# Join stage of a graph-attention and mixture-of-experts kernel: turns and gates of a group in a row, scale before slots, late scatter wait, filling products on TensorE

### What does this kernel compute?

```python
x = x + gnn(xn) + mix(xn)                     # the join writes this x1, 6250 x 256
r = layernorm(x)
logits = r @ gate_w + gate_b                  # 16 experts
topk_vals, topk_idx = top_k(logits, 2)
topk_w = softmax(topk_vals)
# expert e: relu(r @ w1[e] + b1[e]) @ w2[e] + b2[e], for the rows that chose e
y = r + sum(topk_w * chosen experts' outputs)
out = x + layernorm(y) * gamma + beta
```

### What was edited?

On TensorE all turns and gates of a group come before the next group's products, and products into a bank that nobody reads stand at three places. On ScalarE the last two tiles of a group are staged within the next group. On VectorE `invert(g + 1)` moves from behind `choose(g)` to the middle of it, and the wait for the scatters moves from before the slots' computation to just before `slot` and `stage_x` are written.

```diff
@@ -1452,6 +1452,11 @@
                                 m = pe.matmul(out_, row2T[:, b, c * P:(c + 1) * P], gate[:, c, :], start=c == 0, stop=c == 1)
                             m.then_inc(gated, 1)
+                        def keep_going(n):
+
+                            for _ in range(n):
+                                pe.matmul(bank[5][:, 0:C], ident[:, :], gamma_bc[:, :], start=True, stop=True)
+
                         pe.wait_ge(preset, 1)
                         def rank(g):
@@ -1467,15 +1472,19 @@
                             for i in range(G):
                                 turn(g, i)
-                                if left > 0 and i + 2 < G:
-                                    mix(g + 1, i + 2)
                                 if i > 0:
                                     gates(g, i - 1)
                             gates(g, G - 1)
+                            if left > 0:
+                                for i in range(2, G):
+                                    mix(g + 1, i)
+                                keep_going(3)
                             if left > 1:
                                 mix(g + 2, 0)
                                 mix(g + 2, 1)
+                            keep_going(4)
                             rank(g)
+                            keep_going(1)
                         for i in range(G):
                             mix(0, i)
@@ -1511,27 +1520,32 @@
                             act.activation(row2[:, i, :], acc_f[:, bass.ds((g * G + i) * ROW, C)], ACT.Identity,
                                            bias=off[:, i:i + 1], scale=rs[:, i:i + 1]).then_inc(row2_ready, 1)
-                        def group(g, more):
+                        SOON, LATER = G // 2, G - 2
+
+                        def group(g, first, more):
                             act.wait_ge(scaled, g + 1)
                             normed(g, 0)
                             normed(g, 1)
                             for i in range(G):
+                                if not first and LATER + i < G:
+                                    stage_(g - 1, (LATER + i,))
                                 if i + 2 < G:
                                     normed(g, i + 2)
                                 act.wait_ge(row2_turned, g * G + i + 1)
                                 act.copy(row2T[:, i % 2, :], bank[2 + i % 2][:, 0:C]).then_inc(row2T_ready, 1)
+                            stage_(g, range(SOON))
                             if more:
                                 root(g + 1)
-                            stage_(g, range(G // 2 + 1))
+                            stage_(g, range(SOON, LATER))
                             act.wait_ge(e_in, g + 1)
                             act.activation(gap[:, :], gap[:, :], ACT.Exp).then_inc(e_out, 1)
-                            stage_(g, range(G // 2 + 1, G))
                         root(0)
-                        group(0, True)
+                        group(0, True, True)
                         with act.Fori(1, GROUPS - 1) as g:
-                            group(g, True)
-                        group(GROUPS - 1, False)
+                            group(g, False, True)
+                        group(GROUPS - 1, False, False)
+                        stage_(GROUPS - 1, range(LATER, G))
                     @block.gpsimd
                     def _(pool):
@@ -1661,11 +1675,8 @@
                                 dve.wait_ge(masked, 2)
                             chosen.done(dve.tensor_tensor(both[:, 0:G, :], one[:, 0, :, :], one[:, 1, :, :], ALU.add))
                             dve.sem_inc(both_ready, 1)
-                            if not starts(g):
-                                for i in range(G):
-                                    dve.wait_ge(sent[i], 32 * g + COUNTED)
-                            for q in range(2):
-                                chosen.go(dve.tensor_copy(stage_x[:, :, q, C], dest[:, :, q]))
+                            if not last_group:
+                                invert(g + 1)
                             dve.wait_ge(ranked, g + 1)
                             chosen.done(dve.tensor_tensor(place[:, :, :], bank[6][:, 0:G * EXPERTS].rearrange("p (i e) -> p i e", e=EXPERTS),
                                                           over(carry[:, :], G), ALU.add))
@@ -1677,18 +1688,24 @@
                                 for q in range(2):
                                     dve.tensor_tensor(slot_f[:, q, G - 1:G], slot_f[:, q, G - 1:G], beyond[:, :], ALU.add).then_inc(masked, 1)
                                 dve.wait_ge(masked, 4)
-                            chosen.done(dve.tensor_copy(slot[:, :, :], slot_f[:, :, :]))
-                            chosen.done(dve.tensor_scalar(dest[:, :, :], dest[:, :, :], float(2 * P * G), None, ALU.add))
-                            dve.sem_inc(meta_ready, 1)
-
                             dve.wait_ge(e_out, g + 1)
                             chosen.done(dve.tensor_scalar(duo[:, 0, :], gap[:, :], 1.0, None, ALU.add))
                             chosen.done(dve.reciprocal(duo[:, 0, :], duo[:, 0, :]))
                             chosen.done(dve.tensor_tensor(duo[:, 1, :], duo[:, 0, :], gap[:, :], ALU.mult))
                             for q in range(2):
                                 chosen.go(dve.tensor_copy(share_f[:, bass.ds(g * G + q * TILES, G)], duo[:, q, :]))
-                            assert chosen.n == CHOICE, chosen.n
-                            chosen.at(chosen.base + CHOICE)
+
+                            if not starts(g):
+                                for i in range(G):
+                                    dve.wait_ge(sent[i], 32 * g + COUNTED)
+                            chosen.go(dve.tensor_copy(slot[:, :, :], slot_f[:, :, :]))
+                            for q in range(2):
+                                chosen.go(dve.tensor_copy(stage_x[:, :, q, C], dest[:, :, q]))
+                            dve.wait_ge(ch_dve, chosen.base + chosen.n)
+                            dve.sem_inc(meta_ready, 1)
+                            chosen.done(dve.tensor_scalar(dest[:, :, :], dest[:, :, :], float(2 * P * G), None, ALU.add))
+                            assert chosen.n == CHOICE + (0 if last_group else INVERT), chosen.n
+                            chosen.at(chosen.base + chosen.n)
                         share_f = share[:, :, :].rearrange("p q t -> p (q t)")
                         sweep(None, 0)
@@ -1699,7 +1716,6 @@
                             sweep(g, g + 1)
                             spread_of(g + 1)
                             choose(g)
-                            invert(g + 1)
                         group(0)
                         with dve.Fori(1, GROUPS - 1) as g:
```

### Where does the old version spend its time?

How to read it: one execution, slowest core, us unless ns; L and a number is a source line. 1 busy time by engine, 2 the same in 40 slices (tenths; PEclk the granted TensorE clock), 3 DMA queues, 4 the chain that set the end, 5 groups by cost and what they waited for, 6 DMA issues and landing times. The chain is left out here.

```text
span 1763.4 us, 34203 instructions
## 1 busy us (share of the span) xinstructions
PE 1489.2 (84%) x9917; PEld 1206.7 (68%) x9917; DVE 821.6 (47%) x2055; ACT 594.0 (34%) x1620; POOL 1002.7 (57%) x1006
## 2 busy tenths in 40 slices
PE   2796988888885899999999976752799999999977
PEld 1663644545443788887787765541699999999966
DVE  5686444444435655655555267762122222222258
ACT  1683322222222333333332126662233233332343
POOL 4364777777777777777777705555233333333212
PEclk8798999999998999999999988875799999999988
DMA  9666666666665544455554544445757567848375
GB/s 318 214 209 190 172 173 176 177 172 175 176 167 152 135 134 134 134 138 138 137 142 131 152 142 143 153 139 126 242 167 245 177 216 253 281 162 270 118 254 183
DMA packets 180095, 313.67 MB, mean 178 GB/s; under 512 B 24342, under 2 KB 119961, under 8 KB 179632
## 3 DMA queue, kind: packets, MB, share of 16 engines
q0 software_dynamic: 51872, 162.28, 32.7%
q1 hardware_dynamic: 125776, 148.21, 26.1%
q10 hardware_dynamic: 2400, 2.62, 0.5%
HBM read 315.57 MB, written 60.78 MB: 213 GB/s over the span
## 5 line engine op out<-in xcount | busy, mean ns | idle before, releaser
L735 POOL DMA_INDIRECT got<-table,idx x627 | 674.5, 1076 | 209.1 <-issue 148.2
L841 PE MATMUL bank<-got,onehot 128*128 128x264 bf16 x1881 | 294.1, 279 | 68.6 <-DMA got<-table,idx 66.3
L890 PE MATMUL bank<-region,kvz 128*128 128x264 bf16 x2352 | 306.6, 276 | 0.0
L841 PEld LDWEIGHTS bank<-got,onehot 128*128 128x128 bf16 x1881 | 172.2, 98 | 156.7 <-DMA got<-table,idx 98.1
L1926 POOL DMA_INDIRECT moe_d<-region,goal x114 | 112.0, 983 | 291.5 <-DVE region L1906 288.0
L890 PEld LDWEIGHTS bank<-region,kvz 128*128 128x128 bf16 x2352 | 227.1, 98 | 28.6
L1881 ACT ACTIVATE region<-bank,b1T 128x128 f32<-128x128 f32 x456 | 130.4, 369 | 335.0 <-PE bank L1837 335.0
L768 ACT CAST kvz<-bank 128x392 bf16<-128x392 f32 x256 | 124.5, 486 | 282.8 <-PE bank L879 282.0
L1906 DVE TENSOR_TENSOR region<-bank,b_bc 128x256 f32<-128x256 f32 x114 | 48.4, 425 | 328.3 <-PE bank L1847 328.3
L850 PE MATMUL bank<-kvz,region 128*128 128x512 f32 x392 | 180.1, 603 | 6.8 <-DVEq L966 6.4
L1556 POOL DMA_INDIRECT slots_x<-region,slot x98 | 97.8, 998 | 108.0 <-ACT region L1508 64.8
(11 more groups left out here) (286 smaller groups left out, 2070.5 us busy)
## 6 DMA issues: line engine op xcount, KB each, us to landing
region<-in_L_ffn_w SPq DMA_DIRECT2D x116, 512.0 KB
kvz<-in_L_ffn_w SPq DMA_DIRECT2D x112, 512.0 KB
region<-slots_x SPq DMA_DIRECT2D x114, 128.5 KB, 3.4
region<-xnT_d SPq DMA_DIRECT2D x98, 128.0 KB, 2.3
region<-moe_d SPq DMA_DIRECT2D x24, 512.0 KB, 5.2
got<-table,idx POOLq DMA_INDIRECT x627, 3.3
table<-region SPq DMA_DIRECT2D x6, 1386.0 KB, 5.5
xnT_d<-xnT SPq DMA_DIRECT2D x49, 128.0 KB
```

Of the source, the lines that this page charges most:

```text
L735: pool.indirect_dma_start(got[:, i, :, :].rearrange("p q c -> p (q c)"), None, table, bass.IndirectOffsetOnAxis(ap=idx[:, u, i:i + 1], axis=0)
L841: m = pe.matmul(bank[u][:, 0:ROW], onehot[:, i, :], got[:, i, q, :], start=i == 0 and q == 0, stop=i == SLICES - 1 and q == PARTS - 1)
L890: m = pe.matmul(bank[4 + u][:, 0:ROW], pair_counts[u][:, t, :], parts[:, t, q, :], start=t == 0 and q == 0, stop=t == TILES - 1 and q == P ...
```

### How fast was the old version?

| what | value |
|---|---|
| time, median of 3 (lowest, highest) | 1762.21 us (1760.7, 1772.11) |
| the profiled execution's own time, its span | 1764.94 us, 1763.4 us |
| busy in the span: PE, PEld, DVE, ACT, POOL | 1489.2, 1206.7, 821.6, 594.0, 1002.7 us |
| join, first normalization to last scatter issued | about 1045 to 1228 us |
| first normalization of a group, starts | 1136.73, 1164.84, 1188.33 us |
| first scatter of a group, starts | 1135.50, 1164.06, 1187.24, 1210.10 us |
| the last group's slots done | 1209.08 us |
| PE busy, granted clock, 1100 to 1120, 1160 to 1180, 1180 to 1200 us | 13.50 of 20, 0.83; 13.35 of 20, 0.75; 9.57 of 20, 0.51 |
| one `mix` of six matmul records (0.60 + 1.03 us; the first after a pause 1.19 + 1.91 us) | 1.63 us; 3.10 us |
| ACT L1522 copy of a transposed tile, mean | 369 ns |
| ACT L1527 table load for the exponential | 1283 ns |

### What was expected?

The join's chain over ScalarE, TensorE and VectorE sets the pace, about 24.4 us a turn against 23.5; six turns about even, later scatters net +2 to +4 us, giving 1764 us, range 1750 to 1775.

### What happened to the run time?

Change in run time: +1.3%.

| | before | after |
|---|---|---|
| time, median | 1763.41 us | 1787.08 us |
| lowest, highest (4 runs each) | 1760.7, 1772.11 | 1785.73, 1791.15 |
| the profiled execution's own time, its span | 1764.94, 1763.4 | 1787.69, 1786.2 |
| busy PE, DVE, ACT, POOL | 1489.2, 821.6, 594.0, 1002.7 | 1544.2, 821.2, 593.7, 1004.2 |
| ratio after to before, 95% interval | | 1.0131 (1.0108 to 1.0153) |

The account below looks back on a forecast made before the run.

Parts of the forecast that it names:

- this takes TensorE's clock as full: In the join's chain: filling products should give TensorE its full clock, which repays some 2 us of slow first products.
- the gates ended: On TensorE in the join: all turns and gates of a group end about 10 us after the first normalization.
- the sum of one turn: Join's chain, from normalization: sweep ends near 19, statistics near 20, `both` near 23.7, next scale near 24.4 us, against 23.5.
- the forecast's +2 to +4 us: Whole kernel: scatters start 5 us later relative to normalization, the shorter scatter loop gives back 2; net about +2 to +4 us.
- forecast about even: Six turns of the join's chain: about as long as before, with the long turn losing 3 to 4 us.
- The strongest way to a slower kernel: TensorE's clock stays halved in the block of products: 3.1 us each, 7 us more a group, near 1805 us; slower 0.06.
- Scale ahead of the slots: On VectorE in the join: computing the next group's scale before the slots takes about 4 us off the chain.
- The scatters of a group start: GpSimd in the join: scatters start about 4 us after the next normalization instead of 1 us before it.
- the scatter loop: GpSimd's fourteen scatters of a group in the join: about 21 us a turn, against 22.9 us for the last group before.
- The one long turn: The join's 28.1 us turn, VectorE held by scatters: should lose 3 to 4 us, as the late wait hides it.

### Why was the prediction wrong?

Forecast was 1764 us, no measurable change; the kernel took 1787.08 against 1763.41, 1.1 to 1.5% slower.

**The main cause.** TensorE now does all transposes (`turn`) and gate products (`gates`) of a group before the products that the next group's sweep on VectorE waits for, so the sweep waits. This order alone, put into the kernel of before, took 1795.5 us, 1.0193 (1.0166 to 1.0221); the whole change with the order undone took 1768.9, 1.0039 (1.0024 to 1.0054). In the changed kernel VectorE waits 37.2 us for products, 8.8 before, and a turn of the chain (from one group's scale to the next) takes 27.5 us where most took 23 to 24. The order also brings TensorE's clock down: with the same matmuls the granted clock of a turn was 0.86 before and 0.67 to 0.73 with the order alone.

**The step that failed** was one term: "this takes TensorE's clock as full, which the filling products should give and which repays some 2 us". The granted clock was 0.59 in the transposes and gates and 0.52 in the first two products. So the gates ended 11, not 10 us after the normalization, and a product took 2.9 and then 2.5 us instead of 1.4 to 1.6. Instead of 2 us repaid there were 2.6 us lost a turn, some 13 us in the five turns after the first. The filling products stand ahead of the transposes and gates; without them a turn had the same granted clock, 0.75, and the kernel took 1786.3 us, the same within the interval. The 2.6 us show a second time: the first turn took 22.4 us in the changed kernel and 25.0 without filling products, the work on TensorE up to the sweep's products being the same, and only the clock (0.95 against 0.82 over the turn) differing.

**At full clock the sum of one turn held.** Nine more filling products per group, between the transposes and gates, held 2.4 GHz for four turns on end. From the first normalization the statistics then came at 19.4 us (forecast near 20), `both` (the marked choices) at 23.7 (23.7), the next scale at 24.4 (24.4). That the last two fit to a tenth is partly luck: the statistics came 0.6 us sooner than forecast, and from them to the choices it took 4.3 us (4.4 before) where the sum had left 3.7. So a turn in this order takes 24.9 us at full clock and 27.5 at the clock that it gets. The 24.9 include the nine products; where no staged tile hides them, in the first turn, they made it 25.1 us instead of 22.4, and what the order costs at full clock without them wasn't measured. On the whole kernel the forecast's +2 to +4 us didn't come even so: with these products, and a 2 MB load moved away from the scatters (which wasn't tried on the kernel before), the six turns took 149.6 us (143.0 before; forecast about even) and the kernel 1774.2 us beside 1766.1, 1.0048 (1.0033 to 1.0063), some 8 us more.

**The strongest way to a slower kernel** was named, the halved clock in the block of products, but priced at 1805 us with a low chance. The mechanism came; its price was too high, since only the first two of the five products ran at half clock. The third takes 1.03 us for its last four records again, and VectorE's 1.6 us a tile bounds the rest.

**Steps that held.** Scale ahead of the slots: from the marked choices to the next normalization 5.3 us before, 1.1 after. The scatters of a group start 4.35 us after the normalization (1155.98 against 1151.63; forecast about 4), and the scatter loop takes 20.6 us (about 21), so the part behind the sixth turn grew by 2.5 us, from 51.7 to 54.2. The one long turn (28.6 us before) is gone: the turns after the first are 27.4 to 27.9 us. It gained little, as every turn became nearly that long.

**What the other edits are worth.** Scale ahead, late staging and late wait alone, in the old order and without filling products: 0.9975 of before (0.9959 to 0.9992). On top of the late order they took back 0.7% (1.0193 to 1.0123). Both are less than the 4 us a turn that the scale saves on the chain, and in the old order the trace shows two reasons. The slots' work that it jumped over then stands ahead of the sweep, which began 5.5 us after the scale instead of 0.9. And the scatters follow later: the six turns fell from 143.0 to 138.9 us, but the part behind them grew from 51.7 to 56.7. Here, on an engine that is itself on the path, moving work behind a signal mostly moved it.

**The clock.** What it did stands in this trace: from 1179.1 to 1190.0 us TensorE had 9.04 of 10.90 us busy, no pause over 1.4 us, and a granted clock of 0.58, after 1.00 up to 1179. The Trainium skill, "TensorE: Matmul & The Clock Gate", section "A second HAM failure mode: psum-queue depth-cycling", tells of a kernel whose matmul groups with small pauses between them made the clock swing between half and full. This trace agrees that the clock swings with short pauses only, here once a turn: 0.59, 0.52, 1.00, 0.58. Whether the pauses bring it down, or the kind of matmul (transposes and 16-column gates), no run here separates: the filling products that held it up changed both.

### What carries over to other kernels?

Before gathering one engine's work into a block, find which item in it another engine waits for next: here five products moved behind fourteen turns and gates, and the wait grew from 8.8 to 37.2 us. Filling products helped only in the stretch where the clock fell: ahead of it they bought nothing, and inside it 2.6 us a turn net. In the old order, where the prefix count waited behind them, they made a turn 0.9 us longer on average, and the whole kernel 0.64% slower by the ratios. When an experiment's total disagrees with its theory, look at every repetition: four turns here had gained 2.7 to 3.1 us each, and two others hid it.

### What did the runs show of the hardware?

- A row of PE busy at nine tenths doesn't mean a full clock. In slice 24 of the page after, the two rows read 9 and 6. The granted clock fell to 0.58 at 83% busy, in short transposes (0.67 us a pair at half clock) and gates. With one or two unread products between them (22.7 of 24.8 us busy) it stayed at 1.00; behind a pause of 2.59 us, then one of 0.97 us, it was at half.
- The same work can get either clock. In the changed kernel and in the one without filling products, none of which had run yet, TensorE was busy 13.4 of the 15.6 us before the first scale, at a granted clock of 0.83. Behind it the one kept the full clock through seven transposed tiles and their gates, and the other lost it within them.
- A 2 MB broadcast load took 11.5 us to land, and scatters of 128 rows, 3.1 us in the median, took up to 10.1 us in the kernel with nine more filling products, where it was issued at 1166.05 and the long turn began at 1171.05. With the load issued over 130 us earlier, that turn took 24.9 us instead of 35.4, and the longest scatter 7.8 us.
- The exponential's table load was 1283 ns each time, with the activation starting at once behind it (in the changed kernel 1204.08 + 1.28, then 1205.37) and a copy ending right ahead of it (1203.66 + 0.40). The Trainium skill, "ScalarE: Activation LUTs", section "What ACT_TABLE_LOAD costs", gives the same 1283 ns and adds about 1380 ns of draining for a switch of set; the trace agrees on the first and shows no such time here.
